# GpSimd copies in place of DMAs that set key blocks on the diagonals of rings, in a gated delta rule between two mixtures of experts

## The edit

GpSimd copies the blocks of `kTp` and `kEp` from SBUF to SBUF: four copies a chunk for each ring (one a quadrant), in place of four DMAs a chunk for `kTp` and eight for `kEp`. The copies wait for the same products as the DMAs did, and the products wait for the copies through two new semaphores. The blocks of the first chunks are set in GpSimd's program ahead of its part of the inversion (`kTp`) and behind the zeroing of `kEp`. The inverses (`ttp`) stay with SyncE's DMAs.

```diff
--- before.py
+++ after.py
@@ -350,7 +350,7 @@
 
     names = (
 
-        "x_in0 x_in1 const_in rw_sh rw_sd rw_p0 rw_p1 rw_p2 rw_p3 rw_2 rgate rattn small_in x_out0 x_out1 tri_w tri_r inv_w tt_in0 tt_in1 kT_in0 kT_in1 kE_in0 kE_in1 "
+        "x_in0 x_in1 const_in rw_sh rw_sd rw_p0 rw_p1 rw_p2 rw_p3 rw_2 rgate rattn small_in x_out0 x_out1 tri_w tri_r inv_w tt_in0 tt_in1 "
 
         "init_ok zero_ok zeroed0 zeroed1 whi_sh whi_p whi_2 wlo_sh wlo_p wlo_v kept_ok back13 back2 wgt_hi wgt_lo attn_hi attn_lo wo_sc "
 
@@ -365,7 +365,7 @@
         "sq_ok l2_ss l2_sd unit_ok q_unit z_ok ez_ok w_ok lnw_ok g_ok beta_ok "
 
         "cum_ok ge_ok rhsd_ok dec_ok kb_ok qk_ok kT_ok qT_ok mask_ok gm_ok gm_ev scaled_ok kE_ok "
-        "u_init row_ok inv_ok vb_ok pz_ok "
+        "u_init row_ok inv_ok vb_ok pz_ok kT_set kE_set "
 
         "r_ok R_ok d_ok dlt_ok o_ok o_ev su_ok S_ok "
 
@@ -448,17 +448,11 @@
                 sp.dma_start(ffn[1][name][k][:, es, :].bitcast(F32), kept[name][k][:, es, :]).then_inc(s["back2"], 16)
 
             for c in range(NC):
-                if c > 0:
-                    sp.wait_ge(s["r_ok"], NG * c)
-                    if c + 2 < NC:
-                        stage_keys(c + 2)
                 sp.wait_ge(s["d_ok"], NG * (c + 1))
                 if c + 2 < NC:
                     stage_inverses(sp, c + 2, range(NQ))
                 if c < NC - 1:
                     sp.wait_ge(s["su_ok"], NG * (c + 1))
-                    if c + 2 < NC - 1:
-                        stage_scaled(c + 2)
                 if c == NC - 1:
                     for piece in (1, 3, 5):
                         fetch_down("w2l", 1, piece)
@@ -479,20 +473,6 @@
                             fetch_up("w13l", 1, e)
                     if c in (2, 4, 6):
                         fetch_down("w2l", 0, c - 1)
-
-        def stage_keys(c):
-
-            for q in range(NQ):
-                sp.dma_start(kTp[CH * q:CH * q + CH, c % 2, :, q % 2 * CH:q % 2 * CH + CH],
-                             kT[CH * q:CH * q + CH, c * NG:(c + 1) * NG, :].rearrange("p n (h d) -> p (n h) d", h=H)
-                             ).then_inc(s[f"kT_in{c % 2}"], 16)
-
-        def stage_scaled(c):
-            for q in range(NQ):
-                for g in range(NG):
-                    sp.dma_start(kEp[CH * q:CH * q + CH, c % 2, g * H:(g + 1) * H, q % 2 * CH:q % 2 * CH + CH],
-                                 qkv[CH * q:CH * q + CH, c * NG + g, QK:2 * QK].rearrange("p (h d) -> p h d", h=H)
-                                 ).then_inc(s[f"kE_in{c % 2}"], 16)
 
         def clear_sorted(g):
             sp.wait_ge(s["zero_ok"], 1)
@@ -567,19 +547,12 @@
         sp.wait_ge(s["tri_w"], 16 * NQ * len(SENT))
         sp.dma_start(X[:, :, :, :].rearrange("p h s t -> p (h s t)"),
                      tri_out.rearrange("q (n h) s t -> (q n) (h s t)", h=IH)).then_inc(s["tri_r"], 16)
-        sp.wait_ge(s["pz_ok"], 1)
-        stage_keys(1)
-        stage_keys(2)
         sp.wait_ge(s["inv_ok"], 2)
         sp.dma_start(inv_in.rearrange("q (n h) s t -> (q n) (h s t)", h=IH),
                      U[:, :, :, :].rearrange("p h s t -> p (h s t)")).then_inc(s["inv_w"], 16)
         sp.wait_ge(s["inv_w"], 16)
         for c in range(2):
             stage_inverses(sp, c, (0, 1))
-        sp.wait_ge(s["pz_ok"], 2)
-        sp.wait_ge(s["kE_ok"], 1)
-        stage_scaled(0)
-        stage_scaled(1)
         bring_back()
         sorted_tiles(1)
 
@@ -864,7 +837,7 @@
 
             def predict(c, g):
                 pe.wait_ge(s["S_ok"], NG * (c - 1) + g + 1)
-                pe.wait_ge(s[f"kT_in{c % 2}"], 16 * NQ * ((c + 1) // 2))
+                pe.wait_ge(s["kT_set"], c)
                 for i, r, v in each_pair(g):
                     mm = pe.matmul(ps[r, g, v], kTp[r, c % 2, i, :], S[r, c % 2, g, v], start=True, stop=True)
                 mm.then_inc(s["r_ok"], 1)
@@ -904,7 +877,7 @@
 
             def update(c, g):
                 pe.wait_ge(s["dlt_ok"], NG * c + g + 1)
-                pe.wait_ge(s[f"kE_in{c % 2}"], 16 * NQ * NG * (c // 2 + 1))
+                pe.wait_ge(s["kE_set"], c + 1)
                 for i, r, v in each_pair(g):
                     mm = pe.matmul(ps[r, g, v], kEp[r, c % 2, i, :], dlt[r, g, v], start=True, stop=True)
                 mm.then_inc(s["su_ok"], 1)
@@ -1439,6 +1412,31 @@
             pool.memset(ttp[:, :, :, :], 0.0)
             pool.memset(kTp[:, :, :, :], 0.0).then_inc(s["pz_ok"], 1)
 
+        def set_keys(c):
+
+            for q in range(NQ):
+                e = pool.tensor_copy(
+                    kTp[CH * q:CH * q + CH, c % 2, :, q % 2 * CH:q % 2 * CH + CH],
+                    kT[CH * q:CH * q + CH, c * NG:(c + 1) * NG, :].rearrange("p n (h d) -> p (n h) d", h=H))
+            e.then_inc(s["kT_set"], 1)
+
+        def set_scaled(c):
+            for q in range(NQ):
+                blocks_of = kEp[CH * q:CH * q + CH, c % 2, :, q % 2 * CH:q % 2 * CH + CH]
+                e = pool.tensor_copy(
+                    blocks_of.rearrange("p (g h) d -> p g h d", g=NG),
+                    qkv[CH * q:CH * q + CH, c * NG:(c + 1) * NG, QK:2 * QK].rearrange("p g (h d) -> p g h d", h=H))
+            e.then_inc(s["kE_set"], 1)
+
+        def keys_of_steps():
+            for c in range(NC - 2):
+                if c > 0:
+                    pool.wait_ge(s["r_ok"], NG * c)
+                    set_keys(c + 2)
+                if c + 2 < NC - 1:
+                    pool.wait_ge(s["su_ok"], NG * (c + 1))
+                    set_scaled(c + 2)
+
         def zero_scaled_pairs():
             pool.wait_ge(s["inv_w"], 16)
             pool.memset(kEp[:, :, :, :], 0.0).then_inc(s["pz_ok"], 1)
@@ -1478,10 +1476,22 @@
         gather(0, 1)
         attention()
         zero_pairs()
+        pool.wait_ge(s["pz_ok"], 1)
+        set_keys(1)
+        set_keys(2)
+        pool.wait_ge(s["kT_set"], 2)
         first_rows()
         zero_scaled_pairs()
-
+        pool.wait_ge(s["pz_ok"], 2)
+        pool.wait_ge(s["kE_ok"], 1)
+        set_scaled(0)
+        set_scaled(1)
+        pool.wait_ge(s["kE_set"], 2)
         constants_for_positions(1)
+        pool.wait_ge(s["init_ok"], 6)
+        keys_of_steps()
+        pool.wait_ge(s["kT_set"], NC - 1)
+        pool.wait_ge(s["kE_set"], NC - 1)
         dispatch(1, 0)
         dispatch(1, 1)
         gather(1, 0)
```

## What the kernel has to compute

```python
def _step(S, xs):
    qt, kt, vt, gt, bt = xs
    S = S * jnp.exp(gt)[..., None, None]
    pred = jnp.einsum('bhk,bhkv->bhv', kt, S)
    delta = (vt - pred) * bt[..., None]
    S = S + jnp.einsum('bhk,bhv->bhkv', kt, delta)
    return (S, jnp.einsum('bhk,bhkv->bhv', qt, S))

x = x + 0.5 * _L0_ffn_ref(_layernorm(x), ...)   # 8 experts, top 2, and a shared one
x = x + _L0_attn_ref(_layernorm(x), ...)        # the recurrence above, over 256 tokens
x = x + 0.5 * _L0_ffn_ref(_layernorm(x), ...)
```

## Baseline

| | |
|---|---|
| time, median of 3 runs | 715.19 us (714.03 to 716.91) |
| profiled execution: its time, its span | 713.25 us, 711.1 us |
| busy share of the span: PE, VectorE, ScalarE, GpSimd | 70%, 67%, 44%, 34% |
| chain that ended last, by engine | PE 49%, VectorE 17%, DMA 9%, GpSimd 8%, SyncE's DMA queue 8%, issue 6% |
| scaled keys `kEp`, DMAs | 56 of 24 KB, median 2.0 us to landing |
| transposed keys `kTp`, DMAs | 28 of 48 KB, median 3.5 us to landing |

### Profiler output for the unedited kernel

How to read it: one execution, slowest core, us unless ns; L and a number is a source line. 1 busy time by engine, 2 the same in 40 slices (tenths; PEclk the granted TensorE clock), 3 DMA queues, 4 the chain that set the end, 5 groups by cost and what they waited for, 6 DMA issues and landing times.

```text
span 711.1 us, 16760 instructions
## 1 busy us (share of the span) xinstructions
PE 499.7 (70%) x5998; PEld 451.7 (64%) x5998; DVE 475.8 (67%) x1006; ACT 312.6 (44%) x820; POOL 240.4 (34%) x233
## 2 busy tenths in 40 slices
PE   2669998999604999574300059978755789999993
PEld 1258998998603889444300058867644689999992
DVE  4888554466557368899889628977684654546665
ACT  4562455555215588930490012432332435555540
POOL 1558700341352200299379610000007171015134
PEclk9878999999955899887655569999987789999997
DMA  9993676687520000001620233365832134447435
GB/s 224 304 357 126 204 217 208 187 266 214 166 85 1 0 1 1 0 1 27 140 37 0 89 57 47 76 146 136 228 101 89 60 130 146 130 126 210 125 104 164
DMA packets 110339, 87.67 MB, mean 123 GB/s; under 512 B 58180, under 2 KB 102644, under 8 KB 110004
## 3 DMA queue, kind: packets, MB, share of 16 engines
q1 hardware_dynamic: 87328, 56.54, 28.7%
q0 software_dynamic: 6144, 16.79, 7.8%
q10 hardware_dynamic: 16788, 13.27, 6.5%
HBM read 42.35 MB, written 41.45 MB: 118 GB/s over the span
## 4 chain that ended last, share of the span: by engine, by line
PE 49%; DVE 17%; DMA 9%; POOL 8%; SPq 8%; issue 6%; ACT 3%; POOLq 0%; ACTq 0%; DVEq 0%
PE ps L381 12%; PE ps L382 11%; PE ps L383 11%; PE ps L702 3%; SPq L493 3%; PE ps L665 3%; POOL U L1459 3%; DMA xin<-sorted_x 3%; POOL tmpP L1453 3%; POOL yg L1371 2%; DVE ysum L1721 2%; SPq L444 2%; PE ps L608 1%; DVE qkv L1800 1%; DMA xres<-_attn_hidden_states_dram 1%
## 5 line engine op out<-in xcount | busy, mean ns | idle before, releaser
L1358 POOL DMA_INDIRECT sorted_x<-xn,posi x64 | 66.7, 1042 | 161.6 <-DVE posi L1621 137.2
L1371 POOL DMA_INDIRECT yg<-sorted_y,posi x64 | 61.1, 955 | 175.5 <-DMA sorted_y<-ysb 142.2
L1640 DVE TENSOR_TENSOR a<-sil,ps 128x176 f32<-128x176 f32 x124 | 41.6, 336 | 107.6 <-ACT sil L1073 106.4
L1073 ACT ACTIVATE sil<-ps 128x176 f32<-128x176 f32 x124 | 39.4, 318 | 104.1 <-PE ps L383 104.0
L381 PE MATMUL ps<-w2h,al 88*128 (+1 forms) x248 | 81.8, 330 | 1.1 <-DVE al L1653 1.1
L381 PE MATMUL ps<-w13h,xl 128*128 (+1 forms) x216 | 72.7, 336 | 5.1 <-issue 4.5
L382 PE MATMUL ps<-w13l,xh 128*128 (+1 forms) x216 | 71.9, 333 | 0.0
L383 PE MATMUL ps<-w13h,xh 128*128 (+1 forms) x216 | 71.6, 332 | 0.0
L382 PE MATMUL ps<-w2l,ah 88*128 (+1 forms) x248 | 71.0, 286 | 0.0
L383 PE MATMUL ps<-w2h,ah 88*128 (+1 forms) x248 | 70.9, 286 | 0.0
L896 PE MATMUL ps<-R,ttp 64*64 64x64 f32 x384 | 14.3, 232 | 67.3 <-DMA ttp<-inv_in 65.7
(11 more groups left out here) (235 smaller groups left out, 1410.6 us busy)
## 6 DMA issues: line engine op xcount, KB each, us to landing
xin<-sorted_x SPq DMA_DIRECT2D x92, 128.0 KB
sorted_y<-ysb SPq DMA_DIRECT2D x92, 128.0 KB
sorted_x<-zero SPq DMA_DIRECT2D x8, 736.0 KB, 13.9
kept_w13h<-w13h ACTq DMA_DIRECT2D x18, 176.0 KB
kept_w13l<-w13l ACTq DMA_DIRECT2D x18, 176.0 KB
w13h<-kept_w13h SPq DMA_DIRECT2D x18, 176.0 KB, 3.3
w13l<-kept_w13l SPq DMA_DIRECT2D x18, 176.0 KB, 4.9
r<-in_L_ffn_w_dram SPq DMA_DIRECT2D x16, 176.0 KB, 5.5
```

What stands on the lines that cost most here:

```text
L1073: act.activation(t["sil"][:, q % 2, :], ps[:, q % 2, 0:HID], ACT.Silu).then_inc(s["silu_ok"], 1)
L1358: pool.indirect_dma_start(sorted_x[g][:, :], bass.IndirectOffsetOnAxis(ap=ffn[f]["posi"][:, g, n * TOP + k:n * TOP + k + 1], axis=0), rows ...
L1371: pool.indirect_dma_start(t["yg"][:, slot % GR, :], None, sorted_y[g][:, :], bass.IndirectOffsetOnAxis(ap=ffn[f]["posi"][:, g, n * TOP + k ...
L1640: v.tensor_tensor(t["a"][:, q % 2, :], t["sil"][:, q % 2, :], ps[:, q % 2, HID:UP], ALU.mult).then_inc(s["a_ok"], 1)
```

## Forecast, written ahead of the run

SyncE's issuing was taken to bound the later chunks, then TensorE. Savings of 9.6 us in late chunks and 2.7 in chunk 0 sum to 12.3, so 715.2 falls to 702.9, taken as 702 us, range 692 to 711.

## Timing with the edit

Faster: a run takes 1.3% less time than it did.

The changed kernel takes 706.23 us (median of 6 runs, 700.26 to 708.2) against 715.32 us for the kernel before in the same comparison: a ratio of 0.9866, 95% interval 0.9827 to 0.9905. Five further rounds with both kernels gave 705.97 us against 713.62 us, ratio 0.9929 (0.9888 to 0.9969). The ratios leave out executions in a slower state (over 1.5% above the fastest of their kernel), so they need not equal the quotient of the medians: by the two ratios the gain is 9.6 and 5.1 us. The profiled executions took 713.25 us before and 708.2 us after.

What follows compares the result with a forecast made beforehand.

Steps and rivals of the forecast that it cites:

- late chunks: Chunk 3 to chunk 7: without twelve key DMA issues a chunk, 15.8 us falls to TensorE's 13.4, 9.6 us over four chunks.
- first update: Chunk 0: the first update waited 2.74 us for its scaled keys; four copies behind the zeroing save another 2.7 us.
- nothing behind the last chunk gives this back: Behind the last chunk: none of the gain is given back, since the routing starts from that chunk.
- The rival, copies that hold up VectorE: In the loop: 40 copies put 34 us onto VectorE's chain against 12 saved, about 737 us; slower had 0.06.
- GpSimd's own time: On GpSimd: 0.86 us for a copy of 384 elements, 6.9 us a chunk, within the pitch.
- The eight copies ahead of the inversion: First transposed keys: 6.9 us, just fitting GpSimd's 7.57 us wait for the triangles; an overrun delays inversion a microsecond or so.

## Review

### Why the prediction was right, and where its sum was not

The prediction said: SyncE's issuing bounds the late chunks; without the twelve key DMAs a chunk they fall from 15.8 us to TensorE's 13.4, which brings 9.6 us; the first update no longer waits, which brings 2.7; nothing behind the last chunk gives this back; about 13 us faster, at 702 us. The kernel became 9.1 us faster, at 706.23 us (ratio 0.9866, 0.9827 to 0.9905; 0.9929 in a second comparison). Direction and range held. The loop that the prediction added up gave only 5.4 and 3.8 us of it (from chunk 0's products with the inverse to the first indirect DMA behind the chunks, two traces of each kernel). That alone would be about 710 us, so that the first median came as near to 702 as it did is partly luck.

**The main cause of the gain: key blocks came late because SyncE had not yet issued their DMAs, and GpSimd's copies are there in time.** SyncE's queue in the kernel before (start, duration, instruction) shows it issuing without a gap, 0.7 to 0.9 us a key DMA on average:

```profile
458.00 0.93 SPq L448 DMA_DIRECT2D w2h<-kept_w2h  x2
458.98 2.80 SPq L444 DMA_DIRECT2D w13h<-kept_w13h  x4
461.83 1.86 SPq L444 DMA_DIRECT2D w13l<-kept_w13l  x4
463.73 0.38 SPq L448 DMA_DIRECT2D w2l<-kept_w2l  x1
464.15 3.15 SPq L486 DMA_DIRECT2D kTp<-kT  x4
```

and TensorE's timeline of the same kernel shows what that costs in chunk 5:

```profile
470.92 1.61 PE L869 MATMUL ps<-S,kTp 64*64 64x64 f32 x48 [2.16 <-DMA kTp<-kT]
```

The longest wait of that trace, 3.14 us, stands in chunk 7. The place of those keys in the ring was free at 472.5 us, when chunk 5's predictions had ended (470.92 + 1.61); SyncE reached their DMAs 26 us later, and the last landed 4 us after its issue. In the chain (start, duration, what):

```profile
498.51 0.87 SPq L486
...
500.75 3.97 DMA kTp<-kT
```

That it is not the keys' own size was shown by cutting every key DMA of the loop to 16 packets with all issues kept: the loop stayed at 121.2 us (121.3 and 121.1 before), the waits for keys at 9.2 us, and the last of these short DMAs, behind the same weights, took as long to land:

```profile
499.67 4.92 DMA kTp<-kT
```

With the transposed keys put back to DMAs in the changed kernel, so that 8 of the 12 issues a chunk are gone, the loop was 115.9 us and no wait for keys was left.

**First update: right, a little small.** The step from chunk 0 to chunk 1 fell from 11.4 and 12.0 us to 8.0 and 7.8, so 3.4 to 4.2 us for the 2.7 forecast. With only the first two chunks' scaled keys copied it fell to 8.2.

**Late chunks: the term that was mis-sized.** The prediction took the whole pitch of 15.8 us as SyncE's. From chunk 3 to chunk 7 the kernel went from 63.2 to 60.0 us, 3.2 us for the 9.6 forecast, and all of it lies in the step to chunk 7 (18.4 to 14.3 us); the three steps ahead of it together grew by 0.9 us. A queue that issues without a gap is not yet a bound: what counts is where its results are waited for. TensorE's waits in the kernel before (line, waited for: us in total, times, longest) name that sum, and it was there to be read:

```profile
PE ps L869 <- DMA kTp<-kT: 5.3, 2, 3.1
PE ps L909 <- DMA kEp<-qkv: 2.7, 1, 2.7
```

These 8.0 us are close to what the first and last steps gave (7.5 us in the first trace of each kernel; in the second ones 9.7 us of waits and 10.1 us given). In the steps between, keys were mostly in time.

**What gave time back: the weights, inside the loop, where the prediction had no term.** It asked what would give the gain back behind the last chunk only, and there it was nearly right: the step from chunk 7 to the first indirect DMA grew by 0.5 to 1.4 us, and from there to the end all four traces took 176.2 to 176.7. But once SyncE is free it issues the weight loads of the second mixture earlier: its queue in the changed kernel reaches them at 436.78 us, where the kernel before began at 458.00 (the loops began at 414.3 and 413.1).

```profile
436.78 0.99 SPq L448 DMA_DIRECT2D w2h<-kept_w2h  x2
437.81 2.47 SPq L444 DMA_DIRECT2D w13h<-kept_w13h  x4
440.33 2.54 SPq L444 DMA_DIRECT2D w13l<-kept_w13l  x4
```

While they fill the DMA engines, TensorE pauses where no other engine holds it up, and at the same places of its program in every trace in which it does. The pause in chunk 3, in the kernel before and in the second trace of the changed one:

```profile
445.57 0.75 PE L875 MATMUL ps<-dlt,dec 32*32 32x64 f32 x37 [0.45 <-issue]
```

```profile
437.48 0.75 PE L848 MATMUL ps<-dlt,dec 32*32 32x64 f32 x37 [2.63 <-issue]
```

In the 2 us ahead of the one and within the other (columns: stretch, length, busy us and count of PE, its weight load, VectorE, ScalarE, GpSimd, then the granted clock, the DMA share and GB/s) the DMA engines were busy to 0.18 and to 1.03:

```profile
443.57:445.57 2.00, 1.55 (x79) 1.32 (x74) 1.90 (x7) 0.20 (x1) 0.00 (x0) 1.00 0.18 25
```

```profile
435.00:437.00 2.00, 0.00 (x0) 0.00 (x0) 1.97 (x4) 0.00 (x0) 1.36 (x2) 1.00 1.03 359
```

The step from chunk 1 to chunk 6 took 67.5 and 64.2 us before, 69.0 and 69.1 after. With the weights held back behind the loop and every copy in place it took 63.5, its pauses came to 1.3 us in place of 5.0 and 5.5, and the loop to 108.9 us against 115.9 and 117.3: the early weights cost the changed kernel some 7 to 8 us of loop. The late chunks then ran at 13.8 us each (55.3 from chunk 3 to 7), near the 13.4 that the prediction took as TensorE's work a chunk. The change alone does not reach that pace, and it is not TensorE's work alone: in those 55.3 us TensorE was busy for 50.31, 12.6 a chunk, and VectorE for 50.00, 12.5 a chunk.

```profile
447.75:503.03 55.28, 50.31 (x1489) 44.86 (x1489) 50.00 (x107) 20.24 (x51) 11.81 (x17) 1.00 0.09 14
```

Over the eleven traces of all kernels measured, a middle (the step from chunk 1 to chunk 6) with 1.1 to 2.6 us of pauses took 62.4 to 64.2 us, one with 4.1 to 5.7 took 66.7 to 69.2, and one with 7.6 took 73.7. The middle grows by more than the pauses; after some of them TensorE's granted clock falls as well. In the changed kernel a pause of 2.06 us at 471 us is followed by a stretch at a granted clock of 0.50 (1.2 GHz), in which the product with the inverse took 2.83 us in place of 1.61:

```profile
476.45 2.83 PE L869 MATMUL ps<-R,ttp 64*64 64x64 f32 x48 [0.38 <-issue]
```

```profile
476.00:480.00 4.00, 3.62 (x81) 3.47 (x84) 3.33 (x8) 1.44 (x4) 0.00 (x0) 0.50 0.01 4
```

The pauses are waits for TensorE's own program. The view names no releaser for them, but the traces can be counted. TensorE's queue ran 13,286 instructions (weight loads, products, waits and register operations), and the instruction queue `q8` (packets, MB, share) brought 52 packets of 16 KB, one for about 256 instructions:

```profile
q8 instruction: 52, 0.85, 0.5%
```

In the eleven traces 59 pauses marked "issue" stand ahead of these products between the start of the loop and 512 us. All 59 end at an instruction whose number in TensorE's queue leaves 193 to 195 when divided by 256, and all end 1.2 to 1.7 us after a packet of `q8` has come in (at 444.19 and 436.00 us for the two shown above). At the place in chunk 3 the pause was 0.71 us at most in the six traces in which the weights came later, and 1.68 to 3.45 us in the five in which they had the DMA engines full there. This agrees with the Trainium skill, "Runtime: NRT & Kernel Launch", "Instruction fetch mechanics", by which a sequencer streams its program in blocks of 16 KiB through its own DMA queue. The Trainium skill calls the cost there "mostly hidden", and here, behind full DMA engines, it was not.

So an end to the waits for keys does not by itself shorten the loop: with only the first two chunks' scaled keys copied, no wait for keys was left in the one trace (of an execution of 715.24 us), and its loop was still 120.2 us long, with pauses of 2.67 and 2.37 us ahead of chunk 7's product with the inverse.

**The rival, copies that hold up VectorE: there, but small.** VectorE's passes with both inputs in SBUF slow down beside a copy, and copies beside them. In the changed kernel the scaling of the state took 1.25 us beside copies (458.48) and 0.95 alone (489.39), and a copy there 1.14 us, where the ones ahead of the loop took 0.50:

```profile
458.48 1.25 DVE L1890 TENSOR_TENSOR tmpS<-S,ge 128x768 f32<-128x768 f32 x1
458.96 1.14 POOL L1418 COPY kTp<-kT 32x384 f32<-32x384 f32 x1
...
489.39 0.95 DVE L1890 TENSOR_TENSOR tmpS<-S,ge 128x768 f32<-128x768 f32 x1
```

VectorE's busy time grows by 4.5 us in the page (475.8 to 480.3), not by the 34 feared. With the copies of the loop left out and the changed kernel otherwise kept, the loop was 2.6 and 4.0 us shorter, which the whole times could not confirm (ratio 0.989 against 0.987 and 0.993). The Trainium skill, "SBUF — State Buffer", "Who interferes with whom", has a VectorE instruction with two inputs in SBUF contend with a GpSimd instruction that reads SBUF. The trace agrees in that both slow down; the 0.2 to 0.3 us that VectorE loses on a pass is less than the 0.50 us of a whole copy.

**GpSimd's own time: forecast 0.86 us a copy, measured 0.50 alone and 0.69 on average.** The eight copies ahead of the inversion fitted, as forecast.

**What stays open.** The loops account for 5.4 and 3.8 us of the 9.1 and 7.6 by which the medians differ. The load of the triangles ahead of the inversion, beside which eight key DMAs ran before, was some 0.6 us shorter after. The chains show it, two traces of the kernel before and two of the changed one:

```profile
350.67 7.09 DMA X<-tri_out
344.66 6.96 DMA X<-tri_out
352.36 6.32 DMA X<-tri_out
344.68 6.57 DMA X<-tri_out
```

So two executions of one kernel already lie 6 to 8 us apart at the start of this load, ahead of nearly all that the change touches. From there to the end of the span the kernel before took 360.4 and 359.6 us and the changed one 354.0 and 355.8, 3.8 to 6.4 us less. That is in line with the 5.1 us of the second ratio; the 9.1 us of the first medians are more than the traces can place, and the interval of that first ratio alone spans 5.6 us. The kernel with every key DMA cut short took 0.9912 of the time with a loop hardly shorter, and that was not explained either.

### What to carry to other kernels

When one queue issues everything, size the gain from freeing it by the waits of the engine that computes (here 8.0 us of waits for keys), not by the queue's busy time or the chain that runs through it. Then ask what the freed queue will issue sooner, and what that meets: here loads that had been held up moved into earlier chunks and took back 7 to 8 us of the loop, where 3.8 and 5.4 were left. Giving the loads their own place in time is the next thing to try; held back altogether they made the loop 7 us or more shorter and the second mixture late.

### What the runs showed of the hardware that was not expected

- The time to issue a DMA does not follow its size: eight DMAs of scaled keys took 5.99 to 6.95 us of SyncE's queue with 192 packets each and 5.57 to 6.74 us with 16 packets each (one trace each); issued by GpSimd, 0.56 us each. Nor does the landing, behind bulk loads: 3.97 us for 384 packets and 4.92 us for 16.
- TensorE pauses at places that lie a multiple of 256 instructions apart, to within two, in its long straight program, each time until 1.2 to 1.7 us after 16 KB of program have come in: at one such place 0.31 to 0.71 us with the DMA engines at a share of 0.02 to 0.34, and 1.68 to 3.45 us with them full (1.02 to 1.08).
- A copy of 32 partitions x 384 floats takes GpSimd 0.50 us, and up to 1.23 us beside VectorE's passes with two inputs from SBUF.
